# A graph-attention layer over a dense adjacency on Trainium2: the prologue reordered around a joint spread of s1

## The chip, the cores and the metric

The kernel runs on one core of one Trainium2 chip. Times are device microseconds; the kernel before took 993.59 us, the median of three runs from 990.75 to 993.66. Everything below is about one program of about a thousand microseconds, the first hundred of which are a prologue.

## What is computed

```
h   = relu(layernorm(x)) @ W                    # x: 8192 x 128, W: 128 x 128
s1  = h @ a[:128];  s2 = h @ a[128:]
e   = leaky_relu(s1[:, None] + s2[None, :], 0.2)
att = softmax(where(adj > 0, e, -9e15), axis=1) # adj: 8192 x 8192, int32
out = x + elu(att @ h)
```

The softmax is not made entry by entry. exp(leaky_relu(s1 + s2)) is a product of a factor of the row and one of the column, with one pair of factors where s1 + s2 is positive and another where it is negative. So the kernel multiplies two 0/1 masks, "plus" and "minus", with h scaled by the column's factors, and scales the two sums with the row's factors.

## The kernel before

**Main loop.** Rows are handled in 32 pairs of blocks of 128. A pair has four chunks (two row blocks times two halves of the columns' sets). Per chunk ScalarE writes the sign of s1 + s2 (`signs`), VectorE makes edge bytes from the integers of adj (`edges`), combines both (`codes`), transposes and splits them into the masks (`masks`), and TensorE runs 64 products of 128x258, half of them with either mask (`products`, L1075 and L1076). GpSimd issues the loads of adj in the loop. `add_minus`, `finish` and `put_result` on VectorE close a pair. TensorE runs chunk after chunk; a chunk waits for its masks and, at a row block's first half, for the `add_minus` that frees its accumulator.

**Prologue.** x comes in four parts of 16 node blocks, or four groups each (group `gr` = 512 nodes, 16 groups in all). For each part VectorE takes the statistics (`variances`, L642 to L652), ScalarE the root (`root`), VectorE the inverse root (`inverse_roots`). Each group is then normalised by ScalarE (`normalise`, four activations) or GpSimd (L390 and L393, groups 2, 3, 6, 7, 10, 11, 14, 15), transposed by TensorE (L1041) into one of four PSUM banks `work`, and evacuated with the relu and a column sum by ScalarE (L481) or VectorE (L671, groups 11, 13, 15).
- `s2_along(i)` (L996) and `s1_along(i)` (L1005) multiply part i with W a2 and W a1, spread over 32 rows. s2 is copied to a row (`s2_rows`, L487), turned to columns (`s2_turn`, L737), its maximum is spread over the partitions (`largest_spread`, `s2_shifts`, L727 and L730), and the exponentials give the column factors `bexp` and `bscaled` (L539 to L544). s1 of a part is turned (`s1_turn`, L709), spread to the partitions by TensorE (`s1_spread`, L1016) and copied (`s1_copy`, L716), one part after the other, each waiting for the one before. `constants` (L745 to L749) and L584, L585 make the row factors.
- Then h of each group is made (`h_group`, L1032), scaled with the two factors by VectorE (`scaled_factors`, L887, two operations) into a ring of four buffers, rounded to a 16-bit high part by ScalarE (`high_parts`, L534), and the low part is the difference (L335), on GpSimd, and for w = 1 of the groups in `LOW_DVE` = (0, 2, 4, 14) on VectorE (`low`). `scaled_factors(gr)` waits for the low parts of group gr - 4, `h_group(gr)` for `scaled_factors(gr - 4)`.
- Beside this the four chunks of the first pair are made (`first_edges`, L757), and TensorE runs their products group by group as the low parts come (`first_products`), in two rounds of eight groups: row block 0 with group gr, row block 1 with group gr - 4.

Each engine's queue is written out by hand as a list of these calls, and this order is what the change touches. Semaphores order the engines among each other; a queue stands still at a wait.

## Time and profile before

| | us |
|---|---|
| median of the runs (range) | 993.59 (990.75 to 993.66) |
| the profiled execution | 992.82 |
| its span, first to last instruction | 990.8 |
| TensorE busy | 955.6 |
| VectorE busy | 876.3 |
| ScalarE busy | 640.8 |
| GpSimd busy | 729.5 |

PE is TensorE (PEld its weight loads), DVE VectorE, ACT ScalarE, POOL GpSimd. PEclk is the granted clock of TensorE as a share of 2.4 GHz. The timeline rows give start and duration in us, the engine, the line of the kernel, the operation, and in brackets how long the engine was idle ahead of it and what ended that. Duration and distance to the next start differ by some hundredths, as operations of one engine overlap at their ends. Where a row stands for several operations (x4), the duration is that of all.

### The profile page before, as it was taken

Reading aid. Unit: us, or ns where it says so; the run is one execution under the profiler, and the core shown is the slowest. Engines: PE = TensorE matmul, PEld = TensorE weight load, DVE = VectorE, ACT = ScalarE, POOL = GpSimd, SP = SyncE. Lnnn points to the kernel's source line nnn. Section 1 sums busy time; section 2 is a strip of 40 time slices with the busy share of each in tenths; the row PEclk is TensorE's granted clock in tenths of the full one; section 3 lists DMA queues with packets and bytes.
Section 4 is the critical chain, followed back from the end, with each engine's and each line's share of the span. In section 5 each row is a group of like instructions: output and inputs, shape, how many; then the busy total and the mean of one; then the engine's idle time right before and its main releaser. Section 6 shows DMA issues by size and latency. Waiting matters only on the chain.

```text
span 990.8 us, 24322 instructions
## 1 busy us (share of the span) xinstructions
PE 955.6 (96%) x8489; PEld 837.6 (85%) x8613; DVE 876.3 (88%) x1187; ACT 640.8 (65%) x814; POOL 729.5 (74%) x1028
## 2 busy tenths in 40 slices
PE   4878999999999999999999999999999999999997
PEld 3467888888888888888888888888888888888886
DVE  7799998899888988898899888988998889889984
ACT  5867677666666776666666776666667766666670
POOL 5359987768787877777887768778877877778800
PEclk9999999999999999999999999999999999999999
DMA  7455688879987888889888779888988988898820
GB/s 250 187 193 213 232 316 321 309 264 329 344 304 254 337 313 311 302 296 330 300 318 296 298 276 347 296 316 292 342 291 295 329 304 290 306 346 298 295 106 16
DMA packets 92605, 281.43 MB, mean 284 GB/s; under 512 B 48432, under 2 KB 56752, under 8 KB 60848
## 3 DMA queue, kind: packets, MB, share of 16 engines
q0 software_dynamic: 76800, 251.84, 69.8%
q1 hardware_dynamic: 15792, 29.44, 8.0%
q8 instruction: 6, 0.10, 0.0%
q14 instruction: 7, 0.06, 0.0%
HBM read 276.89 MB, written 4.19 MB: 284 GB/s over the span
## 4 chain that ended last, share of the span: by engine, by line
PE 90%; DVE 5%; issue 1%; POOL 1%; ACT 1%; DMA 1%; SPq 0%; DVEq 0%
PE acc_plus L1075 45%; PE acc_minus L1076 44%; POOL uv L335 1%; DVE uv L642 1%; PE work L1032 1%; DMA uv<-in_x_dram 1%; DVE hn L887 0%; DVE edge L770 0%; DVE plus L790 0%; DVE code L780 0%; SPq L277 0%; DVE uv L335 0%; PE acc_minus L996 0%; DVE uv L709 0%; ACT uv L534 0%
## 5 line engine op out<-in xcount | busy, mean ns | idle before, releaser
L1075 PE MATMUL acc_plus<-uv,plus 128*128 128x258 f16 x4096 | 905.4, 274 | 8.6 <-POOL uv L335 7.7
L1076 PE MATMUL acc_minus<-uv,minus 128*128 128x258 f16 x4096 | 905.2, 274 | 0.0
L271 POOL DMA_DIRECT2D raw<-in_adj_dram x960 | 664.9, 715 | 173.2 <-DVE edge L770 132.1
L430 ACT ACTIVATE code<-s2row,s_now 128x1024 int8<-128x1024 f32 x480 | 508.7, 1136 | 63.7 <-DVE plus L790 62.7
L1075 PEld LDWEIGHTS acc_plus<-uv,plus 128*128 128x128 fp8e4 x4096 | 401.7, 98 | 58.8 <-POOL uv L335 9.4
L1076 PEld LDWEIGHTS acc_minus<-uv,minus 128*128 128x128 fp8e4 x4096 | 401.7, 98 | 49.0
L770 DVE TENSOR_SCALAR edge<-raw 128x4096 uint8<-128x4096 int32 x124 | 280.4, 2303 | 9.2 <-issue 9.1
L790 DVE STREAM_TRANSPOSE plus<-code 128x1024 uint32<-128x1024 uint32 x128 | 159.4, 1245 | 56.8 <-PE acc_minus L1076 51.9
L780 DVE SCALAR_TENSOR_TENSOR code<-code,edge 128x1024 uint32<-128x1024 uint32 x128 | 157.2, 1228 | 8.0
L460 ACT ACTIVATE hn<-hn 128x256 f32<-128x256 f32 x32 | 13.3, 417 | 206.5 <-DVE hn L834 206.5
L795 DVE TENSOR_SCALAR minus<-plus 128x1024 uint32<-128x1024 uint32 x128 | 89.9, 702 | 4.4
L450 ACT ACTIVATE scaled_plus<-acc_plus,a_now 128x258 f32<-128x258 f32 x64 | 29.9, 467 | 45.6 <-PE acc_minus L1076 45.6
L805 DVE SCALAR_TENSOR_TENSOR both<-acc_minus,a_minus,scaled_plus 128x258 f32<-128x258 f32 x64 | 30.7, 479 | 11.0 <-ACT scaled_plus L450 11.0
L430 ACT ACTIVATE code<-s2row,s1bias 128x1024 int8<-128x1024 f32 x32 | 35.1, 1138 | 0.0
L335 POOL TENSOR_TENSOR uv<-hn,uv 128x512 f16<-128x512 f32 x14 | 18.9, 1377 | 3.8 <-ACT uv L534 3.8
L1041 PEld LDWEIGHTS work<-ident,hn 128*128 128x128 f32 x64 | 10.8, 200 | 12.4 <-ACT hn L474 9.6
L808 DVE TENSOR_TENSOR uv_more<-both 128x129 f32<-128x129 f32 x64 | 18.9, 295 | 2.2
L830 DVE SCALAR_TENSOR_TENSOR hn<-uv_more,rscale,hn 128x128 f32<-128x128 f32 x64 | 19.7, 349 | 1.1
L1041 PE MATMUL work<-ident,hn 128*128 128x128 f32 x64 | 13.9, 384 | 5.4 <-ACT hn L474 4.8
L390 POOL TENSOR_TENSOR hn<-uv 128x512 f32<-128x512 f32 x8 | 8.3, 1041 | 14.1 <-DVE uv L664 11.0
L335 POOL TENSOR_TENSOR uv<-uv_more,uv 128x512 f16<-128x512 f32 x8 | 14.9, 1880 | 3.4 <-ACT uv L534 3.4
L642 DVE BATCH_NORM_STATS2 uv<-uv 128x6 f32<-128x128 f32 x64 | 12.8, 277 | 4.0 <-DMA uv<-in_x_dram 4.0
(117 smaller groups left out, 308.3 us busy)
## 6 DMA issues: line engine op xcount, KB each, us to landing
raw<-in_adj_dram POOLq DMA_DIRECT2D x960, 256.0 KB, 4.6
raw<-in_adj_dram SPq DMA_DIRECT2D x64, 128.0 KB
raw<-in_adj_dram SPq DMA_DIRECT2D x32, 256.0 KB
uv<-in_x_dram SPq DMA_DIRECT2D x16, 256.0 KB, 5.5
hn<-in_x_dram SPq DMA_DIRECT2D x32, 128.0 KB, 3.7
out_dram<-hn SPq DMA_DIRECT2D x32, 128.0 KB, 4.2
w_sb<-in_L_gnn_W_dram SPq DMA_DIRECT2D x1, 64.0 KB, 3.2
a_sb<-in_L_gnn_a_dram SPq DMA_DIRECT2D x2, 0.5 KB, 3.2
```

The source lines that it names most:

```text
L271: eng.dma_start(raw_rows[q][32 * g:32 * g + 32, s, :], adj_view[g, q // 2, 2 * (q % 2) + s, n, :, :, :]).then_inc(landed, 16)
L335: return eng.tensor_tensor(lo, uv32[gr % UVR][w], hi, ALU.subtract)
L430: act.activation(code[:, slot, s * CC:(s + 1) * CC], s2row[:, h * CC:(h + 1) * CC], ACT.Sign, bias=bias).then_inc(signs_ready, 1)
L450: act.activation(scaled_plus[:, par, :], acc_plus[par][:, 0:2 * R], ACT.Copy, scale=a_now[:, par:par + 1]).then_inc(plus_scaled, 1)
L770: dve.tensor_scalar(edge[:, :, 2 * s2 * CC:(2 * s2 + 2) * CC].rearrange("p h (s c) -> p s h c", c=CC), raw_rows[q].rearrange("p s (h c) -> ...
L780: dve.scalar_tensor_tensor(code_words[slot], code_words[slot], TWO4, edge_words[slot], ALU.bitwise_xor, ALU.bitwise_and).then_inc(code_rea ...
L790: dve.transpose(plus[:, slot, :].rearrange("p (t s a) -> p s t a", s=NS, a=32), code_words[slot].rearrange("p (s t b) -> p s t b", s=NS, b ...
L795: dve.tensor_scalar(minus[:, slot, :], plus[:, slot, :], SIGN4, 1, ALU.bitwise_and, ALU.logical_shift_right).then_inc(masks_ready, 1)
L805: dve.scalar_tensor_tensor(both[:, par, :], acc_minus[par][:, 0:2 * R], a_minus[:, bass.ds(b, 1)], scaled_plus[:, par, :], ALU.mult, ALU.a ...
L1041: ins = pe.transpose(work[gr % 4][:, P * k:P * (k + 1)], hn[:, gr % 4, k, :], ident[:, :])
L1075: pe.matmul(acc_plus[par][:, 0:2 * R], plus8[slot][:, gr % NT, k, :], uv[:, j, 0:2 * R], **ends)
L1076: ins = pe.matmul(acc_minus[par][:, 0:2 * R], minus8[slot][:, gr % NT, k, :], uv[:, j, UW:UW + 2 * R], **ends)
```

## The change

- **Queues.** The lists of calls of ScalarE, VectorE and TensorE for the prologue are rewritten. ScalarE's loop over groups becomes a list. `first_edges(0)` moves from between the evacuations to after `s2_largest`, `column_means` from among the scaled factors to between `s2_turn(2)` and `s2_turn(3)`, the last part of the bound on W behind `evacuate(15)`, and `s2_rows(2)` and `(3)` behind `bscaled`.
- **s1.** Parts 1 to 3 are turned one by one into columns of their own, in different PSUM banks, and then spread by one `s1_spread((1, 2, 3))` and copied by one `s1_copy((1, 2, 3))`. `s1_along(3)` stands behind the first products.
- **s2.** `s2_turn` reads PSUM and not the row that ScalarE copied; `s2_rows` waits for it.
- **GpSimd** normalises a group with four tensor_scalar over 128 elements (multiply and add, both factors per partition) where it had two tensor_tensor over 512.
- **VectorE** evacuates groups 9 and 10 too, and makes the low parts (w = 1) of groups 0, 9, 11, 13, 14, 15. The statistics take one operation less per part. The spreading of W a goes to ScalarE (`spread_wa`), and so do the row factors (`row_factors`, two Relu and two Exp).

```diff
-        s1_ps = acc_plus[1]
+        s1_ps = [acc_plus[1], acc_plus[1], acc_minus[1], acc_plus[1]]
         misc_ps = acc_minus[1]
         mean_ps = acc_minus[1][:, 0:F]
         max_ps = acc_minus[1][:, F:2 * F]
         s1b_ps = acc_minus[1][:, 512 - NS * NB:512]
+        HB = 4
...
-        DVE_EVACS = (11, 13, 15)
-        LOW_DVE = (0, 2, 4, 14)
+        DVE_EVACS = (9, 10, 11, 13, 15)
+        LOW_DVE = (0, 9, 11, 13, 14, 15)
...
-            for i, gr in enumerate(POOL_GROUPS):
-                def along(row):
-                    return ln[:, row, NQ * gr:NQ * gr + NQ].rearrange("p (g o) -> p g o", o=1)\
-                        .to_broadcast([P, NQ, F])
-
+            for gr in POOL_GROUPS:
                 pool.wait_ge(rstd_ready, gr // GP + 1)
                 if gr >= 4:
                     pool.wait_ge(turned, gr - 3)
-                pool.tensor_tensor(hn[:, gr % 4, :, :], x_sb[:, gr // GP, :, gr % GP, :], along(7), ALU.mult)\
-                    .then_inc(scaled, 1)
-                pool.wait_ge(scaled, i + 1)
-                pool.tensor_tensor(hn[:, gr % 4, :, :], hn[:, gr % 4, :, :], along(3), ALU.add)\
-                    .then_inc(hn_pool, 1)
+                for g in range(NQ):
+                    b = NQ * gr + g
+                    ins = pool.tensor_scalar(hn[:, gr % 4, g, :], x_sb[:, gr // GP, g, gr % GP, :], ln[:, 7, b:b + 1],
+                                             ln[:, 3, b:b + 1], ALU.mult, ALU.add)
+                ins.then_inc(hn_pool, 1)
...
-                act.wait_ge(s2_mm, i + 1)
+                act.wait_ge(s2_turned_parts, i + 1)
...
+            def spread_wa():
+
+                act.wait_ge(pe_weights, 3)
+                act.activation(wa_rep[:, :, :], misc_ps[:, 128:130].rearrange("p (i o) -> p i o", o=1)
+                               .to_broadcast([P, 2, 32]), ACT.Copy).then_inc(wa_ready, 1)
+
             root(0)
-            for gr in range(G):
-                if gr not in POOL_GROUPS:
-                    normalise(gr)
-                if gr % GP == 1 and gr // GP + 1 < XP:
-                    root(gr // GP + 1)
-                if gr == 4:
-                    act.wait_ge(weights_step, 4)
-                    act.activation(small[:, 3:4], small[:, 2:3], ACT.Sqrt, scale=float(F)).then_inc(bound_root, 1)
-                if gr >= 2 and gr - 2 not in DVE_EVACS:
-                    evacuate(gr - 2)
-                if gr in (10, 14):
-                    s2_rows(gr // 4 - 2)
+            normalise(0)
+            normalise(1)
+            spread_wa()
+            root(1)
+            evacuate(0)
+            evacuate(1)
+            normalise(4)
+            evacuate(2)
+            normalise(5)
+            evacuate(3)
+            root(2)
+            evacuate(4)
+            normalise(8)
+            evacuate(5)
+            evacuate(6)
+            normalise(9)
+            root(3)
+            evacuate(7)
+            evacuate(8)
+            normalise(12)
+            normalise(13)
+            s2_rows(0)
+            evacuate(12)
+            act.wait_ge(weights_step, 3)
+            act.activation(small[:, 3:4], small[:, 2:3], ACT.Sqrt, scale=float(F)).then_inc(bound_root, 1)
             act.wait_ge(minus_one, 1)
-            act.activation(small[:, 12:13], small[:, 7:8], ACT.Exp)
-            for gr in (G - 2, G - 1):
-                if gr not in DVE_EVACS:
-                    evacuate(gr)
+            act.activation(small[:, 11:12], small[:, 7:8], ACT.Exp)
+            evacuate(14)
+            s2_rows(1)
             act.wait_ge(s1bias_ready, 1)
             act.wait_ge(s2_copied, 2)
-            signs(0, 0, (0,))
-            s2_rows(2)
-            s2_rows(3)
-            signs(0, 0, (1, 2))
+            signs(0, 0, (0, 1, 2, 3))
...
-                act.wait_ge(s1bias_ready, XP)
+                act.wait_ge(s1bias_ready, 2)
...
+            def row_factors():
+
+                act.wait_ge(s1col_ready, 1)
+                for i in range(2):
+                    act.activation(zmax[:, i, :], s1col[:, :], ACT.Relu, scale=(2 * i - 1) * (1.0 - ALPHA),
+                                   bias=small[:, 18 + i:19 + i]).then_inc(zmax_ready, 1)
+                act.wait_ge(zmax_ready, 2)
+                act.activation(a_plus[:, :], zmax[:, 0, :], ACT.Exp, scale=-1.0).then_inc(aexp_ready, 1)
+                act.activation(a_minus[:, :], zmax[:, 1, :], ACT.Exp, scale=-1.0).then_inc(aexp_ready, 1)
...
-            signs(0, 0, (3,))
+            s2_rows(2)
             act.wait_ge(bscaled_ready, 1)
             act.activation(bexp[:, :, :], bexp[:, :, :], ACT.Copy, scale=FP16_TOP).then_inc(bexp_ready, 1)
 
+            s2_rows(3)
             high_parts(0)
...
             s1_columns()
             high_parts(8)
+            row_factors()
             signs(0, 3, (0, 1))
...
-            act.wait_ge(s2_step, 5)
-            act.activation(a_plus[:, :], zmax[:, 1, :], ACT.Exp).then_inc(aexp_ready, 1)
-            act.activation(a_minus[:, :], zmax[:, 2, :], ACT.Exp).then_inc(aexp_ready, 1)
...
-                dve.tensor_tensor(ln[:, 5, part], m2_e, m2_o, ALU.add)
+                dve.scalar_tensor_tensor(ln[:, 5, part], m2_e, F * EPS, m2_o, ALU.add, ALU.add)
                 after(dve.tensor_tensor(ln[:, 0, part], mean_e, mean_o, ALU.add))
-                dve.tensor_scalar(ln[:, 5, part], ln[:, 5, part], 1.0 / F, EPS, ALU.mult, ALU.add)
                 after(dve.scalar_tensor_tensor(ln[:, 6, part], ln[:, 4, part], 0.25, ln[:, 4, part],
-                                               ALU.mult, ALU.mult))
-                dve.tensor_tensor(ln[:, 1, part], ln[:, 6, part], ln[:, 5, part], ALU.add).then_inc(var_ready, 1)
+                                                 ALU.mult, ALU.mult))
+                dve.scalar_tensor_tensor(ln[:, 1, part], ln[:, 5, part], 1.0 / F, ln[:, 6, part],
+                                         ALU.mult, ALU.add).then_inc(var_ready, 1)
...
-            def weights_end():
-
-                dve.wait_ge(ones_ready, 1)
+            def weights_largest():
+
                 dve.wait_ge(pe_weights, 3)
-                for i in range(2):
-                    ins = dve.tensor_scalar(wa_rep[:, i, :], ones[:, 0:32], misc_ps[:, 128 + i:129 + i], None,
-                                            ALU.mult)
-                ins.then_inc(weights_step, 1)
                 dve.reduce_max(small[:, 2:3], misc_ps[:, 256:256 + F], AX.X).then_inc(weights_step, 1)
...
-            def s1_copy(i):
-
-                dve.wait_ge(s1_spread_mm, i + 1)
-                dve.tensor_copy(by_quarter(s1bias[:, :, :].rearrange("p b s -> p (b s)"), i),
-                                by_quarter(s1b_ps, i)).then_inc(s1bias_ready, 1)
+            def s1_copy(parts):
+
+                dve.wait_ge(s1_spread_mm, 2 if parts[0] else 1)
+                dve.tensor_copy(by_quarter(s1bias[:, :, :].rearrange("p b s -> p (b s)"), parts),
+                                by_quarter(s1b_ps, parts)).then_inc(s1bias_ready, 1)
...
-                dve.wait_ge(s2_copied, i + 1)
+                dve.wait_ge(s2_mm, i + 1)
                 if i == 0:
                     wait_normalised(dve, GP - 1)
                 dve.transpose(s2_turned[:, 16 * i:16 * (i + 1), :].rearrange("p (t k) a -> p t k a", k=NK),
-                              s2row[:, 512 * i:512 * (i + 1)].rearrange("p (t b k) -> p t k b", b=32, k=NK))\
+                              s2_ps[i % 2][:, :].rearrange("p (t k b) -> p t k b", b=32, k=NK))\
...
-            def constants():
-
-
-                dve.wait_ge(s1col_ready, 1)
-                dve.tensor_scalar(zmax[:, 0, :], s1col[:, :], small[:, 1:2], None, ALU.add).then_inc(s2_step, 1)
-                dve.wait_ge(s2_step, 3)
-                dve.tensor_scalar(zmax[:, 1, :], zmax[:, 0, :], 1.0 - ALPHA, 0.0, ALU.mult, ALU.min)\
-                    .then_inc(s2_step, 1)
...
+            variances(0)
+            inverse_roots(0)
+            weights()
+            for i in range(1, XP):
+                variances(i)
+                inverse_roots(i)
+            evacuate((9,))
+            evacuate((10,))
+            s2_turn(0)
+            evacuate((11,))
+            s1_turn(0)
+            weights_largest()
+            evacuate((13,))
+            s2_turn(1)
+            evacuate((15,))
+            s1_copy((0,))
+            bound()
+            s2_turn(2)
+            column_means()
+            s2_turn(3)
+            s2_largest()
+            first_edges(0)
+            s2_shifts()
...
+            codes(0, 0)
             dve.wait_ge(bscaled_ready, 1)
             scaled_factors(0)
-            codes(0, 0)
+            masks(0, 0, first=True)
+            s1_turn(1)
+            low(0)
+            scaled_factors(1)
             s1_turn(2)
-            low(0)
-            masks(0, 0, first=True)
-            scaled_factors(1)
-            column_means()
-            s1_copy(2)
+            scaled_factors(2)
+            first_edges(1)
             s1_turn(3)
-            scaled_factors(2)
             scaled_factors(3)
-            low(2)
-            s1_copy(3)
+            codes(0, 1)
+            s1_copy((1, 2, 3))
             scaled_factors(4)
-            codes(0, 1)
-            low(4)
             scaled_factors(5)
...
             scaled_factors(10)
-            constants()
+            low(9)
             scaled_factors(11)
             scaled_factors(12)
+            low(11)
             codes(0, 3)
             scaled_factors(13)
             masks(0, 3)
             scaled_factors(14)
+            low(13)
             scaled_factors(15)
             low(14)
+            low(15)
             edges(1, 0)
...
+                    pe.wait_ge(s2_turned_parts, i - 1)
...
-                if i:
-                    pe.wait_ge(s1_transposed, i)
+                if i == 2:
+                    pe.wait_ge(s2max_ready, 1)
+                elif i:
+                    pe.wait_ge(s1_transposed, i - i // 3)
...
-            def s1_spread(i):
-
-                pe.wait_ge(s1_transposed, i + 1)
-                if i:
-                    pe.wait_ge(s1bias_ready, i)
+            def s1_spread(parts):
+
+                pe.wait_ge(s1_transposed, parts[-1] + 1)
                 pe.wait_ge(ident_ready, 2 + NQ * NQ)
                 for g in range(NQ):
-                    ins = pe.matmul(by_quarter(s1b_ps, i)[:, g, :], sel[:, g, :, :].rearrange("p q a -> p (q a)"),
-                                    s1_turned[:, :, 0], start=True, stop=True)
+                    ins = pe.matmul(by_quarter(s1b_ps, parts)[:, g, :], sel[:, g, :, :].rearrange("p q a -> p (q a)"),
+                                    s1_turned[:, 4 * NS * parts[0]:4 * NS * (parts[-1] + 1), 0], start=True, stop=True)
...
-                if gr == GP + 2:
-                    pe.wait_ge(weights_step, 4)
-
-                if gr == 9:
+                if gr == 7:
+                    pe.wait_ge(wa_ready, 1)
+                    s2_along(0)
+                if gr == 11:
+                    s2_along(1)
                     s1_along(0)
-                if gr == 11:
-                    s1_spread(0)
-                if gr in (7, 11, 15):
-                    s2_along(gr // GP - 1)
+                if gr == 13:
+                    pe.wait_ge(weights_step, 3)
+                    s1_spread((0,))
+                if gr == 15:
+                    s2_along(2)
             s2_along(3)
             h_group(0)
+            largest_spread()
+            h_group(1)
             s1_along(1)
-            h_group(1)
-            largest_spread()
             h_group(2)
-            pe.wait_ge(s2max_ready, 1)
-            s1_spread(1)
             s1_along(2)
             h_group(3)
-            s1_spread(2)
-            s1_along(3)
...
-                    if gr == 1:
-                        s1_spread(3)
+                    if gr == 0:
+                        s1_along(3)
+                    if gr == 2:
+                        s1_spread((1, 2, 3))
                 if first == 0:
                     pe.wait_ge(mean_step, 2)
-                    pe.wait_ge(s1bias_ready, XP)
+                    pe.wait_ge(s1bias_ready, 2)
```

## Rows read from the trace of the kernel before

**Rows 1.** The page: busy time of the engines, and VectorE's group of edge operations
```profile
PE 955.6 (96%) x8489; PEld 837.6 (85%) x8613; DVE 876.3 (88%) x1187; ACT 640.8 (65%) x814; POOL 729.5 (74%) x1028
...
L770 DVE TENSOR_SCALAR edge<-raw 128x4096 uint8<-128x4096 int32 x124 | 280.4, 2303 | 9.2 <-issue 9.1
```
**Rows 2.** Busy time by stretch; columns as in the first line
```profile
core 0: us, PE busy (x) PEld busy (x) DVE busy (x) ACT busy (x) POOL busy (x), PEclk, DMA share, GB/s
...
90.00:105.00 15.00, 11.24 (x70) 8.09 (x69) 14.96 (x15) 11.31 (x18) 14.30 (x10) 0.77 0.35 145
...
200.00:400.00 200.00, 200.00 (x1820) 178.28 (x1848) 180.12 (x219) 130.89 (x156) 156.68 (x225) 1.00 0.84 305
```
**Rows 3.** The chain of waits that ended last: start, us, what
```profile
110.72 0.28 PE acc_plus L1075
...
983.75 0.12 PE acc_minus L1076
```
**Rows 4.** Timeline of VectorE, normalisation and first edges
```profile
16.98 0.95 DVE L686 TENSOR_SCALAR wa_rep<-uv,acc_minus 128x32 f32<-128x32 f32 x2 [0.36 <-issue]
...
27.13 0.90 DVE L649 TENSOR_SCALAR uv<-uv 128x16 f32<-128x16 f32 x1
...
34.00 2.45 DVE L757 TENSOR_SCALAR edge<-raw 128x4096 uint8<-128x4096 int32 x1
```
**Rows 5.** Timeline of GpSimd, from the start to the last normalisation
```profile
1.67 2.47 POOL L379 COPY uv<-ident 128x32 f32<-128x32 f32 x16
10.03 1.04 POOL L390 TENSOR_TENSOR hn<-uv 128x512 f32<-128x512 f32 x1 [5.90 <-DVE uv L664]
11.15 1.04 POOL L393 TENSOR_TENSOR hn<-hn,uv 128x512 f32<-128x512 f32 x1
...
34.37 2.96 POOL L393 TENSOR_TENSOR hn<-hn,uv 128x512 f32<-128x512 f32 x1
```
**Rows 6.** Timelines of TensorE and ScalarE, from the last s2_along to bscaled
```profile
40.43 1.06 PE L996 MATMUL acc_minus<-hn_t_high,wa_rep 128*32 128x512 f32 x8 [1.10 <-DVE hn_t_high L671]
...
38.26 1.28 ACT L506 ACT_TABLE_LOAD   x1
...
41.27 1.08 ACT L487 ACTIVATE s2row<-acc_plus 128x512 f32<-128x512 f32 x1
...
47.34 0.42 ACT L544 ACTIVATE bscaled<-bexp,small 128x128 f32<-128x128 f32 x1
```
**Rows 7.** Timeline of VectorE, from s2_shifts to the masks of the loop's first chunk
```profile
46.22 0.23 DVE L730 TENSOR_SCALAR small<-small 128x2 f32<-128x2 f32 x1
...
51.85 1.34 DVE L335 TENSOR_TENSOR uv<-hn,uv 128x512 f16<-128x512 f32 x1
...
56.37 1.28 DVE L899 TENSOR_SCALAR uv<-uv,colmean 128x128 f32<-128x128 f32 x1
...
60.89 0.73 DVE L335 TENSOR_TENSOR uv<-both,uv 128x512 f16<-128x512 f32 x1
...
86.81 0.24 DVE L745 TENSOR_SCALAR zmax<-s1col,small 128x64 f32<-128x64 f32 x1
87.08 1.17 DVE L747 TENSOR_SCALAR zmax<-zmax 128x64 f32<-128x64 f32 x1
...
100.46 6.41 DVE L770 TENSOR_SCALAR edge<-raw 128x4096 uint8<-128x4096 int32 x2
...
109.44 0.72 DVE L795 TENSOR_SCALAR minus<-plus 128x1024 uint32<-128x1024 uint32 x1
```
**Rows 8.** Timeline of TensorE: the first product, and the first after the last waits
```profile
55.92 0.27 PE L1075 MATMUL acc_plus<-uv,plus 128*128 128x258 f16 x1
...
96.26 0.40 PE L1075 MATMUL acc_plus<-uv,plus 128*128 128x258 f16 x1 [1.19 <-POOL uv L335]
```
**Rows 9.** Timeline of GpSimd: low parts alone and beside VectorE
```profile
51.47 1.16 POOL L335 TENSOR_TENSOR uv<-hn,uv 128x512 f16<-128x512 f32 x1
...
71.90 3.08 POOL L335 TENSOR_TENSOR uv<-scaled_plus,uv 128x512 f16<-128x512 f32 x1 [1.89 <-ACT uv L534]
...
99.95 4.77 POOL L335 TENSOR_TENSOR uv<-uv_more,uv 128x512 f16<-128x512 f32 x2
```
**Rows 10.** Busy time and granted clock of two stretches (columns as in rows 2)
```profile
92.50:95.00 2.50, 0.98 (x8) 0.70 (x8) 2.50 (x4) 2.50 (x5) 2.50 (x2) 1.00 0.50 210
95.00:97.50 2.50, 1.31 (x7) 0.89 (x7) 2.46 (x4) 1.54 (x3) 2.50 (x3) 0.59 0.51 213
```

93 lines of the change are left out of this document (38 added, 55 removed).

## The prediction

> **What bounds the kernel now.** I read the page first: TensorE is busy for 96% of the span [rows 1]. That is an average, so next come the stretches. From 200 to 400 us TensorE is busy for all of its 200 us while VectorE has 10% to spare [rows 2]. The chain of waits is on TensorE's products from 110.72 us on and leaves them only for the last pair, 7 us before the end [rows 3]. The change touches nothing of the loop, so what it can give or take is one thing: when TensorE can start the loop's first chunk, now 110.72 us. Every microsecond by which that start moves moves the end, as long as VectorE, with its 10% of slack, can follow.
>
> Two conditions release that start: TensorE is done with the first pair's products, and VectorE has made the masks of the next chunk (masks(1, 0), whose last operation ends at 110.16 us) and one add_minus of 0.5 us [rows 7]. They come out together, so both queues have to be followed. From 90 to 105 us VectorE is busy for 14.96 of 15 us and GpSimd for 14.30, while TensorE has only 11.24 and a mean clock of 0.77 [rows 2]. So the prologue is held by VectorE and GpSimd, which also get in each other's way, and not by TensorE.
>
> **How they get in each other's way.** VectorE's L335, the subtraction for a low part, took 1.34 us at 51.85 where GpSimd's had begun at 51.47 with 1.16 us [rows 7, 9]: it lies until GpSimd is done, then works for about 0.5. The other way round GpSimd's took 3.08 us at 71.90 under a VectorE edge operation of 2.3 us [rows 9]. The same shows in L899 (1.28 us), in L747 (1.17 us where L745, of the same shape, took 0.24) and in the two L770 of 6.41 us at 100.46, whose mean in the kernel is 2.30 [rows 1, 7]. So in the prologue those operations of VectorE and those of GpSimd run one after the other.
>
> **The change, first half (to s2_shifts).** In the normalisation weights_end goes from between two parts (L686 alone 0.95 us, with the wait and the maximum around it 1.5) [rows 4]. Of that I count 1.1: ScalarE's new hand-written order has root(2) and root(3) behind one more evacuation and normalisation, about 0.4 us each time. The dropped L649 is 0.1 us in a quiet part; its 0.90 at 27.13, under a GpSimd operation, lies before root(3), which will be late by ScalarE's queue anyway, so I count nothing for it [rows 4].
>
> GpSimd's group is now two operations over 512 elements, 1.04 us each, 1.12 apart [rows 5]. Four tensor_scalar over 128 elements take their place; the trace has none. Lower bound: the plain copies of 32 elements, 16 in 2.47 us, 0.15 each; upper bound: 1.12 each, as if the length did not matter. I take 0.3, a quarter of 1.04 plus a start, since that form is nearest: 1.2 us a group for 2.2. The gain is hidden, since TensorE needs the last group only at about 36.8 us and even at the old speed it would be there by 33; this one goes from nothing to a large loss at the upper bound (rival D). In a sentence apart: the Trainium skill (GPSIMD Engine Reference, Engine selection) calls one-input operations roughly line rate and two-input ones about twice as slow; by that the group would be near 1 us, and the sum would not change.
>
> What does count is that first_edges(0) leaves the place where it held GpSimd: it ran at 34.00 for 2.45 us, and GpSimd's last normalisation took 2.96 instead of 1.04 at 34.37 and ended at 37.3 [rows 4, 5]. Behind that came the last transposes, the evacuations with a 1.28 us table load between ScalarE's, and s2_along(3) at 40.43 [rows 6]. Gone are 1.9 us of GpSimd, 1.1 of VectorE and the load (it moves to where ScalarE waits). That is an upper bound of about 3.0; the lower is 0, if TensorE's own queue takes over. It partly does: s2_along(1), s1_along(0) and the wait for s1_turn(0) ahead of s1_spread((0,)) now stand among the transposes of groups 12 to 15. Followed operation by operation this queue gives 37.5 for the last transpose and s2_rows(1) 38.6, so s2_along(3) at 38.7: 1.7 us earlier.
>
> From there to the end of s2_shifts it is 6.0 us now (40.43 to 46.45) [rows 6, 7]. s2_turn reads PSUM and no longer waits for ScalarE's copy of 1.08, and s1_turn(1) moves behind; column_means (0.4) and first_edges(0) (2.3) come in. I get 5.9: s2_shifts ends at **44.6**. ScalarE then has bscaled 1.3 us later, as now (46.45 to 47.76) [rows 6]. The two s2_rows (about 1.05 each) that used to lie ahead now stand behind bscaled and ahead of high_parts(0): low part 0 is ready at about 51.2 and the first product comes at 51.7 for 55.92 [rows 8]. That does not decide, as VectorE is the queue that is full.
>
> **Second half (s2_shifts to the loop).** VectorE needs 63.7 us for it now (46.45 to 110.16) [rows 7]. Changes in what it has to do, undisturbed: constants goes to ScalarE, -0.6; column_means went ahead, -0.4; two of three s1_copy go, -0.25 with their starts; s1_turn(1) comes in, +0.85; two more low parts (six for four, 0.65 from start to start), +1.3. Together +0.9. Changes in what it loses to GpSimd: L899 no longer meets it, -1.0; L747 and its twin, -1.9; the low parts of groups 9, 11, 13 and 15 are off GpSimd, so that it is done before edges(1, 0) and the two L770 take 4.6 instead of 6.41, -1.8 (now GpSimd's last two take 4.77 us beside them [rows 9]); against it the low parts moved to VectorE are of the kind that waits, 0.6 us a piece at worst (1.34 against 0.73 at 60.89 [rows 7]): I count +0.7 for all, as GpSimd is early at some of them. Sum: 63.7 + 0.9 - 1.0 - 1.9 - 1.8 + 0.7 = 60.6. So masks(1, 0) ends at 44.6 + 60.6 = **105.2** for 110.16, and with add_minus the start is 105.8.
>
> TensorE's side: twelve pieces of eight products stand between 96.26 and 110.2, 13.9 us where 96 products of 0.11 are 10.6; the other 3.4 are the clock, granted 0.59 in the stretch from 95.0, that is 1.2 GHz for most of it, after the waits at 92.5 to 96 in which TensorE had little to do [rows 8, 10]. In the new order masks(0, 3), which releases the last eleven, come at about 93, and there are waits before it as now (low parts of groups 11 and 12 by GpSimd): 93 + 9.7 + 3.4 = 106.1. With a start at 106.2 for 110.72 the gain is **4.5 us**. The joint spread of s1 saves TensorE two s1_spread of about 0.9 each, but moves s1_along(3) (2.0) behind the first product; beside VectorE's chain neither counts. row_factors costs ScalarE some 0.9 us ahead of signs(0, 3), which are wanted 8 us later.
>
> The profiled execution took 992.82 us (span 990.8), the runs' median is 993.59: 0.1% apart. 993.6 - 4.5 = **989.1**.
>
> **The rivals.**
> **A, the forecast**, VectorE's queue with fewer collisions, start near 106: 989.1, chance 0.50.
> **B, the cover is better than I count.** Besides the three collisions named, VectorE loses now about 7 us to others and to waits (63.7 less 51.5 of undisturbed work is 12.2, less 4.7). With four fewer low parts on GpSimd at the end, half of that could go: start at 102.5 to 103, time 985.5 to 986. For: GpSimd's 14.30 of 15 us. Against: most of it lies before 90 us, where GpSimd gets two low parts more (groups 2 and 4). Chance 0.16.
> **C, the collisions move instead of going.** The sum of what VectorE and GpSimd must do one after the other hardly falls (two low parts of 1.16 change for two of 0.6). If the new low parts each wait for GpSimd and the excess stays at 12.2, the second half takes 64.6, masks end at 109.2 and the gain is 0.9: 992.7. The Trainium skill (SBUF — State Buffer, SBUF: two separate sides) states such a rule: an operation of VectorE with two SBUF inputs and a GpSimd one that reads SBUF exclude each other for their whole length. L335 at 51.85 agrees with it, with its 1.34 us. Chance 0.24.
> **D, slower: GpSimd's four small operations.** With 1.12 us each a group takes 4.5, the eight groups 35.8 from 10.0 us on, and the last is there at 45.8 instead of the 36.8 at which it is wanted: 9.0 late, 989.1 + 9.0 = 998.1. It eats the gain from 0.98 us an operation and is measurably slower from 1.07. Against it: 128x32 copies in 0.15. Chance 0.08.
> That the change does not do what it says (the order of the queues as written makes another wait, nothing moves): 993.6, chance 0.02.
>
> **The numbers.** A measurement of this kernel can tell about 0.3% from no change, 3.0 us: faster is under 990.6, slower over 996.6. Faster: B and most of A (0.44), 0.60. Same: C but for 0.02, the rest of A, nothing moved, 0.30. Slower: D and a bit of C with runs that scatter by 2.9 us, 0.10. The range from 984.5 to 993.8 takes in A, B and C with their bounds and leaves out D.
>
> **What would show it.** s2_shifts should end at 44 to 45.5, the first product come at 51 to 53, L335 be on VectorE at groups 9, 11, 13, 14, 15 with about 1 us each, edges(1, 0) take 4.6 to 5, the loop's first product come at 106. It is wrong if GpSimd's tensor_scalar are over 0.5 us, if the second half of VectorE still takes 64 us, or if TensorE idles in the loop after 115 us because its lead ran into loads or masks.

## The result and the profile after

| us | before | after |
|---|---|---|
| median of the runs (range) | 993.62 (990.75 to 993.85) | 982.71 (982.54 to 983.88) |
| the profiled execution | 992.82 | 982.67 |
| its span | 990.8 | 981.0 |

The ratio is 0.9899, with a 95% interval from 0.988 to 0.9919: 10.9 us faster, where the forecast was 4.5 with 984.5 as its lowest time. The spans differ by 9.8; the last microsecond lies in the scatter of the kernel before, whose runs span 3 us here and whose medians in the experiments below lie from 992.1 to 993.5.

The page of the kernel after, against [rows 1], and its stretches, against [rows 2, 10] (same columns):
```profile
PE 948.7 (97%) x8473; PEld 832.5 (85%) x8597; DVE 870.5 (89%) x1184; ACT 640.3 (65%) x813; POOL 718.9 (73%) x1042
...
L390 POOL TENSOR_SCALAR hn<-uv 128x128 f32<-128x128 f32 x32 | 14.0, 459 | 12.8 <-DVE uv L684 10.4
```
```profile
35.00:37.50 2.50, 2.01 (x16) 1.15 (x16) 1.83 (x6) 2.41 (x4) 0.00 (x0) 1.00 0.49 170
85.00:87.50 2.50, 1.57 (x8) 1.01 (x8) 2.47 (x3) 1.64 (x3) 1.99 (x2) 0.70 0.51 213
...
90.00:105.00 15.00, 12.53 (x114) 10.84 (x114) 14.67 (x16) 12.42 (x15) 10.42 (x16) 1.00 0.75 243
200.00:400.00 200.00, 200.00 (x1821) 178.26 (x1847) 180.17 (x222) 132.37 (x159) 154.73 (x225) 1.00 0.84 304
```
For comparison, the kernel before in the first of these stretches:
```profile
35.00:37.50 2.50, 2.50 (x14) 2.11 (x11) 1.55 (x2) 0.96 (x3) 2.34 (x1) 0.51 0.50 174
```
The loop is as before (200.00 of 200 us). So the gain lies in its start, as the forecast had it, and the timelines of the kernel after give the milestones (TensorE, then VectorE, then GpSimd, each in order of time):
```profile
35.49 1.07 PE L997 MATMUL acc_minus<-hn_t_high,wa_rep 128*32 128x512 f32 x8 [0.80 <-ACT s2row L486]
...
47.37 0.28 PE L1074 MATMUL acc_plus<-uv,plus 128*128 128x258 f16 x1 [1.36 <-POOL uv L337]
...
85.93 0.35 PE L1074 MATMUL acc_plus<-uv,plus 128*128 128x258 f16 x1 [2.11 <-POOL uv L337]
...
100.95 0.28 PE L1074 MATMUL acc_plus<-uv,plus 128*128 128x258 f16 x1 [2.47 <-DVE both L807]
...
24.88 0.34 DVE L667 TENSOR_TENSOR uv<-uv 128x16 f32<-128x16 f32 x1
...
25.54 0.17 DVE L670 SCALAR_TENSOR_TENSOR uv<-uv 128x16 f32<-128x16 f32 x1
...
27.16 0.17 DVE L684 SCALAR_TENSOR_TENSOR uv<-uv 128x16 f32<-128x16 f32 x1
...
36.61 0.72 DVE L750 STREAM_TRANSPOSE uv<-acc_minus 128x512 f32<-128x512 f32 x1 [0.60 <-PE acc_minus L997]
...
40.06 0.23 DVE L743 TENSOR_SCALAR small<-small 128x4 f32<-128x4 f32 x1
...
88.65 0.68 DVE L337 TENSOR_TENSOR uv<-hn,uv 128x512 f16<-128x512 f32 x1
...
91.22 1.48 DVE L337 TENSOR_TENSOR uv<-uv_more,uv 128x512 f16<-128x512 f32 x1
92.62 4.48 DVE L772 TENSOR_SCALAR edge<-raw 128x4096 uint8<-128x4096 int32 x2
...
99.68 0.70 DVE L797 TENSOR_SCALAR minus<-plus 128x1024 uint32<-128x1024 uint32 x1
...
27.44 3.48 POOL L390 TENSOR_SCALAR hn<-uv 128x128 f32<-128x128 f32 x8 [1.76 <-DVE uv L684]
```

The last inverse root ends at 27.3 (L684), s2_shifts at 40.29 (L743), masks(1, 0) at 100.38 (L797):

| us from the span's start | before | forecast | after |
|---|---|---|---|
| last s2_along starts | 40.43 | 38.7 | 35.49 |
| s2_shifts ends | 46.45 | 44.6 | 40.29 |
| first product | 55.92 | 51.7 | 47.37 |
| masks(1, 0) end | 110.16 | 105.2 | 100.38 |
| loop's first product | 110.72 | 106.2 | 100.95 |
| VectorE, s2_shifts to masks(1, 0) | 63.7 | 60.6 | 60.1 |

Of the 9.8 us, 6.2 are made before s2_shifts ends, where 1.85 was forecast, and 3.6 behind it, where 3.1 was. The first half is the place to explain.

Such milestones scatter between executions. VectorE's statistics of part 1 wait for the load of x, which no edit touches, and begin at 11.14 us in the kernel before and at 10.75 after; over all the profiled executions of this document they begin between 9.75 and 11.41. So differences of a few tenths in the first half prove nothing, and some 0.4 of the 6.2 is not the change's.

The chain of waits of the kernel after, from 27 to 42 us (start, us, what), shows what holds it now:
```profile
27.77 2.80 ACT hn L473 x7
30.57 0.99 ACT s2row L486
31.56 0.51 ACT hn_t_high L480 x2
...
32.18 1.28 ACT L524
...
33.68 0.58 ACT hn_t_high L480 x2
34.26 0.99 ACT s2row L486
...
35.49 1.10 PE acc_minus L997 x8
...
36.61 0.73 DVE uv L750
```
This is ScalarE's hand-written list, without a gap: normalise(12) and (13), s2_rows(0), evacuate(12), the table load L524, evacuate(14), s2_rows(1). Only then does TensorE get the PSUM bank that s2_along(3) writes. GpSimd, done at 30.9, and VectorE are not on it. The chain of the kernel before, over the same stretch, was another:
```profile
29.73 1.04 ACT s2row L487
...
30.80 1.11 DVE uv L737
...
33.82 1.64 PE acc_minus L996 x8
35.46 1.06 PE work L1041 x4
...
37.23 1.02 ACT s2row L487
...
38.28 1.13 DVE uv L737
39.40 0.59 DVE hn_t_high L671 x2
```
It goes twice through ScalarE's copy of s2 and VectorE's turn of that copy, with TensorE's s2_along(1) and transposes between. GpSimd's 2.96 us is not on it. ScalarE stood idle for 1.63 us at 34.9, and its table load at 38.26 [rows 6] lay beside the chain; after, it lies on it.

### The profile page after: what moved, and what is told of

It reads as the page before. It is cut to its first block, busy times and chain, and to the rows that moved or that the text cites. A ratio compares the mean times of both kernels' runs of the same rounds, so it can differ in the third digit from the quotient of the medians.

```text
span 981.0 us, 24297 instructions
## 1 busy us (share of the span) xinstructions
PE 948.7 (97%) x8473; PEld 832.5 (85%) x8597; DVE 870.5 (89%) x1184; ACT 640.3 (65%) x813; POOL 718.9 (73%) x1042
## 4 chain that ended last, share of the span: by engine, by line
PE 89%; DVE 3%; ACT 3%; POOL 2%; issue 1%; DMA 1%; SPq 0%; DVEq 0%; ACTq 0%
PE acc_plus L1074 45%; PE acc_minus L1075 45%; POOL uv L337 2%; ACT hn L473 1%; DMA uv<-in_x_dram 1%; DVE hn L895 0%; ACT uv L558 0%; DVE edge L772 0%; ACT code L429 0%; ACT uv L480 0%; DVE plus L792 0%; DVE uv L663 0%; SPq L279 0%; DVE code L782 0%; DVE uv L337 0%
## 5 line engine op out<-in xcount | busy, mean ns | idle before, releaser
L797 DVE TENSOR_SCALAR minus<-plus 128x1024 uint32<-128x1024 uint32 x128 | 90.4, 706 | 4.4
L390 POOL TENSOR_SCALAR hn<-uv 128x128 f32<-128x128 f32 x32 | 14.0, 459 | 12.8 <-DVE uv L684 10.4
L1082 PEld LDWEIGHTS <-uv 128*128 128x128 f16 x124 | 12.2, 98 | 4.2 <-DVE minus L797 2.7
```

The costliest lines, as they stand in the source:

```text
L797: dve.tensor_scalar(minus[:, slot, :], plus[:, slot, :], SIGN4, 1, ALU.bitwise_and, ALU.logical_shift_right).then_inc(masks_ready, 1)
```

## The experiments

Each is a small edit of the kernel before (names with b_) or after (a_), compared with runs of the kernel before made beside it. "x over after" is the difference of medians against 982.71, whose runs were made at another time.

### The second half: low parts and row factors

**a_low**: the low parts as before.
```diff
-        LOW_DVE = (0, 9, 11, 13, 14, 15)
+        LOW_DVE = (0, 2, 4, 14)
```


> The changed kernel with the low parts of VectorE as before: groups 0, 2, 4, 14 instead of 0, 9, 11, 13, 14, 15. Theory 1 (the second half is VectorE's queue, and taking low parts off GpSimd at the end saves the collision of edges(1, 0), 1.9 us, for 1.3 of own work): the two L772 take about 6.4 us again, the start of the loop is 1 to 2 us later than 100.95. Theory 2 (the places of the low parts are worth nothing, what GpSimd loses at the end it gains at the start): within 0.5 us. Theory 3 (GpSimd becomes late for TensorE in groups 12 and 13, TensorE waits and its clock falls to 1.2 GHz): 3 us or more.

Measured 989.08, ratio 0.9965 (0.9954 to 0.9977), 6.4 over after: the dearest edit of the second half, and more than the 3.6 that half had gained. Timelines of a_low, VectorE, GpSimd, TensorE, and then its stretch:
```profile
92.71 6.41 DVE L772 TENSOR_SCALAR edge<-raw 128x4096 uint8<-128x4096 int32 x2
...
93.77 6.37 POOL L337 TENSOR_TENSOR uv<-uv_more,uv 128x512 f16<-128x512 f32 x2
...
100.19 0.40 PE L1072 MATMUL acc_plus<-uv,plus 128*128 128x258 f16 x1 [4.20 <-POOL uv L337]
```
```profile
100.00:102.50 2.50, 2.31 (x11) 1.64 (x12) 1.51 (x2) 0.37 (x1) 2.50 (x6) 0.50 0.51 121
```
VectorE loses 1.9 us (6.41 for 4.48), as counted. But the price is on the other side: GpSimd, whose low part takes 1.16 alone [rows 9], needs 6.37 for two under VectorE's edge operations; TensorE waits 4.20 for them and then runs at a granted clock of 0.50, that is 1.2 GHz. The masks(1, 0) end 3.8 later than after (104.17), the whole span is 6.9 longer; the difference is TensorE's. I had priced the collision by what VectorE loses and left out that TensorE waits for the loser.

**a_const**: the row factors' three operations go back to VectorE, behind scaled_factors(10).

```diff
-            row_factors()
...
+            act.activation(a_plus[:, :], zmax[:, 0, :], ACT.Exp).then_inc(aexp_ready, 1)
+            act.activation(a_minus[:, :], zmax[:, 1, :], ACT.Exp).then_inc(aexp_ready, 1)
...
+                dve.tensor_scalar(zmax[:, 2, :], s1col[:, :], small[:, 1:2], None, ALU.add).then_inc(s2_step, 1)
...
+            constants()
             low(9)
```


> The changed kernel with the row factors' three operations on VectorE again (constants, ahead of low(9)). Undisturbed they are 0.6 us, with GpSimd's low parts beside them 2.5 in the kernel before. Theory 1: VectorE is the queue that is full, the start of the loop moves by their whole duration, 0.6 to 2.5 us. Theory 2 (VectorE has waits behind them that take it up): under 0.3 us.

Measured 985.21, ratio 0.9932 (0.9916 to 0.9949), 2.5 over after; in the trace edges(1, 0) starts 1.4 later (94.02 for 92.62). One of the three meets GpSimd and takes 1.16 us, as L747 did [rows 7]; with low(9) behind them, which now takes 1.65 for 0.68, they fill 3.0 us where low(9) alone filled 0.6. Some of that comes back, as low(11) no longer meets GpSimd (0.74 for 1.50), and 1.4 is left. The runs' 2.5 is what I had given the removal (0.6, and 1.9 for the collision); the trace, of the fastest of the four runs, has less.

**a_better**: two low parts fewer on VectorE than after, groups 9 and 13 back to GpSimd, which is idle from 92.2 to 95.8 in the kernel after.
```diff
-        LOW_DVE = (0, 9, 11, 13, 14, 15)
+        LOW_DVE = (0, 11, 14, 15)
```


> The changed kernel with the low parts of groups 9 and 13 on GpSimd, which idles 3.5 us from 74.8 and 1.9 us from 87.0 there; VectorE keeps 0, 11, 14 and 15. Theory 1 (VectorE's queue sets the start of the loop, two low parts undisturbed are 1.2 us): the loop starts 1 us earlier than 100.95 and the kernel is 0.7 to 1.2 us faster than the changed one. Theory 2 (GpSimd then comes late for TensorE and VectorE's L797 and edges wait for it, as in a_low): no gain or up to 2 us slower.

Timeline of TensorE in a_better:
```profile
99.72 0.28 PE L1072 MATMUL acc_plus<-uv,plus 128*128 128x258 f16 x1 [2.04 <-DVE both L807]
```
Measured 981.57 (981.45 to 982.04), ratio 0.9889 (0.9874 to 0.9904). The loop starts 1.2 us earlier than after, at 99.72; 0.4 of that lies ahead of s2_shifts, where the edit changes nothing, and 0.9 behind it (59.2 for 60.1). The interval overlaps that of the kernel after, but the two ranges of times don't touch and the trace shows the step, so this is probably the best of all, by 1.1 us. What pays is not "low parts on VectorE" but that GpSimd has none open when VectorE begins the edges.

### The first half: is it the collision of the first edges with GpSimd?

My theory was that first_edges(0), under which GpSimd's last normalisation took 2.96 us [rows 4, 5], was the price in the first half.

**b_edges**: in the kernel before, first_edges(0) moves behind s2_largest.
```diff
-            first_edges(0)
             evacuate((13,))
...
             s2_largest()
+            first_edges(0)
```


> The kernel before with one call moved: first_edges(0) stands behind s2_largest instead of ahead of the last evacuations. Theory 1 (the collision of first_edges(0) with GpSimd's last normalisation held the prologue's first half): GpSimd's last L393 falls from 2.96 to 1.04 us, s2_along(3) starts some 1.9 us earlier than 40.43. But VectorE now has the 2.3 us of edges between s2_largest and s2_shifts, where it only waited some 0.7 us, so s2_shifts ends about where it did (46.5) and first_edges(1) is no later: the end moves by 0 to -1.5 us. Theory 2 (the collision cost nothing that counts, TensorE's queue is next): L393 shortens, s2_along(3) stays within 0.5 us of 40.4, and the kernel is 1 to 2 us slower.

Timelines of b_edges, GpSimd, TensorE, VectorE:
```profile
34.72 1.04 POOL L393 TENSOR_TENSOR hn<-hn,uv 128x512 f32<-128x512 f32 x1
...
38.75 1.06 PE L996 MATMUL acc_minus<-hn_t_high,wa_rep 128*32 128x512 f32 x8 [1.27 <-DVE hn_t_high L671]
...
46.55 0.23 DVE L730 TENSOR_SCALAR small<-small 128x2 f32<-128x2 f32 x1
```
The collision is gone (1.04) and s2_along(3) comes at 38.75, 1.7 earlier: to 0.05 the forecast's 38.7, but by chance, as that had the shorter statistics in it too, and here 0.6 of the 1.7 is an earlier load (part 1's statistics begin at 10.56 for 11.14). Yet s2_shifts ends at 46.8, not earlier than before, as the edges now stand in front of it, and the runs give 993.53 for 992.51, ratio 1.0011 (1.0001 to 1.0021). Alone this edit gives nothing.

**b_stats**: the kernel before with wa_rep made by ScalarE, L649 dropped, and the maximum and the bound on W behind variances(2) and (3).

```diff
-            weights_end()
             variances(2)
-            bound()
+            weights_end()
             inverse_roots(2)
             variances(3)
+            bound()
```


> The kernel before with the shorter chain of statistics alone: W a is spread by ScalarE, the maximum and the bound stand where VectorE waits for the root, and one operation per part is gone (L649). Theory 1 (VectorE's chain to the last rstd held the first half): rstd of part 3 is there at about 27.3 instead of 29.6 us, 2.3 earlier, and s2_shifts and the end follow by 1.5 to 2.3 us. Theory 2 (the rest of the first half is held by GpSimd's collision and by TensorE at half clock): rstd comes 2.3 earlier but s2_shifts moves by under 0.5 us and the end by 0 to 0.5.

Measured 995.41, ratio 1.0032 (1.0014 to 1.0049). The timeline of ScalarE shows a wait that my own edit made, for the maximum that I had moved:
```profile
21.28 0.20 ACT L505 ACTIVATE small<-small 128x1 f32<-128x1 f32 x1 [3.21 <-DVE small L689]
```
So it says nothing on the statistics. **b_both**, the same with b_edges, has the same fault.

> The kernel before with both: the shorter chain of statistics and first_edges(0) behind s2_largest. Theory 1: what the two gave alone adds up, 2 to 4 us. Theory 2 (they cover each other): together they give clearly more than the sum, since only then is TensorE fed without the gap after which its clock falls: s2_along(3) starts near 36 to 37 and the transposes of groups 12 to 15 run at the full clock (about 0.55 us for four, instead of 0.74).

Measured 997.47, ratio 1.0043 (1.0029 to 1.0057).

**b_stats2** leaves the maximum and the bound where they were.

```diff
+                if gr == 1:
+                    act.wait_ge(pe_weights, 3)
+                    act.activation(wa_rep[:, :, :], misc_ps[:, 128:130].rearrange("p (i o) -> p i o", o=1)
+                                   .to_broadcast([P, 2, 32]), ACT.Copy).then_inc(wa_ready, 1)
...
-                dve.tensor_scalar(ln[:, 5, part], ln[:, 5, part], 1.0 / F, EPS, ALU.mult, ALU.add)
```


> b_stats held ScalarE for 3.2 us at the square root of the bound, as the maximum stood behind the statistics of part 2; here the maximum and the bound keep their old places, and only the spreading of W a (to ScalarE) and L649 leave VectorE's chain in the kernel before. Theory 1 (the statistics chain holds the first half): rstd of part 3 ends about 28.0 instead of 29.7 us, s2_shifts and the end follow by 1 to 1.7 us. Theory 2 (the queue behind it is held by ScalarE's row copies and GpSimd): rstd comes 1.5 us earlier, s2_shifts by under 0.7 us, the end by under 0.7.

Measured 991.32 for 992.54, ratio 0.9983 (0.9974 to 0.9992): 1.2 faster. s2_shifts ends at 45.85, 0.6 earlier; the collision stays and has only moved along, 2.97 us at 33.86.

**a_edges**: from the other side, first_edges(0) early in the kernel after, behind the maximum of W.

```diff
             weights_largest()
+            first_edges(0)
...
             s2_largest()
-            first_edges(0)
```


> The changed kernel with first_edges(0) early again, between the maximum of W and evacuate(13). GpSimd's last normalisation ends at 30.9 and VectorE gets there at 31.6, so no collision. Theory 1 (the early place cost by its collision alone): evacuate(13) and (15) come 2.3 and about 1.7 us later, s2_along(3) moves from 35.5 to about 37, but the 2.3 us between s2_largest and s2_shifts are gone for 0.5 of waiting; s2_shifts ends within 0.5 us of 40.3 and the end moves by under 1 us. Theory 2 (the new place is worth it by itself): s2_shifts ends 1.5 us or more later and the end follows.

Measured 983.50, ratio 0.991 (0.9894 to 0.9927), 0.8 over after, within what the runs can't tell from it. GpSimd is done by then, so there is nothing to collide with, and s2_shifts ends at 40.05 for 40.29. The place of the first edges does not carry the first half's gain in either order. It does count behind: in this trace the second half takes 61.75 for 60.1, as codes(0, 0) waits 0.95 for ScalarE's signs and low(0) then meets GpSimd (1.67 for 0.73).

**a_pool**: GpSimd's two tensor_tensor in the kernel after.

```diff
-                for g in range(NQ):
...
-                ins.then_inc(hn_pool, 1)
+                pool.tensor_tensor(hn[:, gr % 4, :, :], x_sb[:, gr // GP, :, gr % GP, :], along(7), ALU.mult)\
+                    .then_inc(scaled, 1)
...
+                pool.tensor_tensor(hn[:, gr % 4, :, :], hn[:, gr % 4, :, :], along(3), ALU.add)\
+                    .then_inc(hn_pool, 1)
```


> The changed kernel with GpSimd's normalisation as before: two operations over 512 elements (1.04 us each, 1.12 apart) for the four of 0.44. A group takes 2.1 us for 1.74. Theory 1 (hidden, as TensorE takes groups 14 and 15 at 32.6 us and GpSimd is done at 30.9): the last group is there at about 31.7 and the end moves by under 0.5 us. Theory 2 (groups 10 and 11 were on the way of evacuate(10) and evacuate(11), and the two-input form holds up VectorE's small operations): 1 us or more slower.

Measured 984.56, ratio 0.9922 (0.9905 to 0.9939), 1.8 over after; s2_shifts ends at 42.5, 2.2 later, and the last inverse root at 28.5, 1.2 later (0.3 of it by a later load). The form that I had put down as hidden matters, and partly by a way that I had not seen. Timeline of VectorE in a_pool:
```profile
20.00 0.90 DVE L675 SCALAR_TENSOR_TENSOR uv<-uv 128x16 f32<-128x16 f32 x1
```
The same operation takes 0.17 in the kernel after, beside the last of GpSimd's tensor_scalar (at 25.54, above), and the two that are held up there take 0.34 (at 24.88) and 0.27 for some 0.19. The Trainium skill (SBUF — State Buffer, SBUF: two separate sides) has an operation of VectorE with two SBUF inputs and one of GpSimd that reads SBUF exclude each other for the whole instruction. The 0.90 agrees, beside a GpSimd operation of 1.11 us that had begun at 19.76. So do the 0.34 and 0.27, beside operations of about 0.5: the shorter the one that holds the way, the shorter the wait. The 0.17 at 25.54 fits less well, as GpSimd's last operation is recorded until 25.67.

### The first half: s2_turn from PSUM, and ScalarE's order

**a_s2row**: in the kernel after, s2_turn reads ScalarE's copy again, with s2_rows(2) and (3) ahead of it as before.
```diff
-                dve.wait_ge(s2_mm, i + 1)
+                dve.wait_ge(s2_copied, i + 1)
...
-                              s2_ps[i % 2][:, :].rearrange("p (t k b) -> p t k b", b=32, k=NK))\
+                              s2row[:, 512 * i:512 * (i + 1)].rearrange("p (t b k) -> p t k b", b=32, k=NK))\
```


> The changed kernel with s2_turn reading the copied row in SBUF again, and s2_rows ahead of it as before (parts 2 and 3 behind the first signs). Theory 1 (reading PSUM is a part of the first half's gain, since the turn takes 0.71 us from PSUM and took 1.11 from SBUF, and the copy of 1.0 us lies between): s2_shifts ends 1.5 to 2.5 us later than 40.3 and the end is 1.5 to 2.5 us later. Theory 2 (the turns lie beside TensorE's queue): under 0.5 us.

Measured 990.99 for 992.51, ratio 0.9987 (0.9978 to 0.9997): 8.3 over after, most of the gain. Timelines of VectorE and TensorE:
```profile
30.56 1.08 DVE L751 STREAM_TRANSPOSE uv<-s2row 128x512 f32<-128x512 f32 x1 [3.03 <-ACT s2row L486]
...
33.28 1.06 PE L1018 MATMUL acc_minus<-uv 128*128 128x16 f32 x8 [2.77 <-DVE small L705]
...
38.30 1.94 PE L998 MATMUL acc_minus<-hn_t_high,wa_rep 128*32 128x512 f32 x8 [1.15 <-DVE hn_t_high L692]
```
ScalarE's copy stands behind normalise(13); VectorE waits 3.03 for it; TensorE waits 2.77 for VectorE at the spread, and s2_along then takes 1.94 where it takes 1.07. s2_shifts ends at 46.0, 5.7 later, though the last inverse root came 1.0 earlier in this execution (26.3). Does the turn from PSUM give that by itself?

**b_turn**: it, alone, in the kernel before.

```diff
-                act.wait_ge(s2_mm, i + 1)
+                act.wait_ge(s2_turned_parts, i + 1)
...
-                dve.wait_ge(s2_copied, i + 1)
+                dve.wait_ge(s2_mm, i + 1)
```


> The kernel before with s2_turn reading PSUM directly and s2_rows waiting for it, nothing else. a_s2row cost 8 us in the changed kernel, so theory 1 (VectorE and ScalarE wait for each other through the row copy, also in the old order): the turns take 0.71 us instead of 1.11, VectorE's idle 2.4 us ahead of turns 2 and 3 goes, s2_shifts ends 2 to 3.5 us earlier than 46.45 and the end follows. Theory 2 (what the copy costs is made by the new order, where the turn of part 0 stands ahead of three things TensorE waits for): s2_shifts ends only about 1 us earlier, the end moves by 0.5 to 1.5 us.

Measured 993.80, ratio 1.0013 (1.0004 to 1.0022), 1.3 slower. VectorE reaches the first edges earlier, where they hold the first of GpSimd's last two operations (timeline of GpSimd):
```profile
33.33 3.09 POOL L390 TENSOR_TENSOR hn<-uv 128x512 f32<-128x512 f32 x1
```
**b_two** (b_stats2 with b_turn) and **b_three** (b_two with b_edges) add them up.

> The kernel before with the edits of b_stats2 and of b_turn together; first_edges(0) keeps its old place. Theory 1 (terms add): the end moves by the sum of the two, within 0.7 us. Theory 2 (the first half is several chains side by side, so that one cut helps little and two help more): more than the sum by 1 us or more, s2_shifts ends under 43 us.

> The kernel before with the edits of b_stats2 and b_turn and, third, first_edges(0) behind s2_largest (b_edges). Alone they gave -1.2, +1.3 and +1.0 us, the first two together nothing, and in both of these VectorE reached first_edges(0) earlier and met GpSimd's last group again (2.97 and 3.09 us for 1.04). Theory 1 (each gain was eaten by the collision, which moved along with VectorE's queue; only with the edges out of the way do the others count): GpSimd's last group has no long operation, s2_along(3) starts at 36.5 to 37.5 us, s2_shifts ends at 43 to 44, the end is 2 to 3.5 us below the kernel before. Theory 2 (the terms just add, and the first half's gain comes from ScalarE's and TensorE's new order): the sum of -1.2, +1.3, +1.0, s2_shifts at 46 or later and the end 0 to 1.5 us above the kernel before.

b_two: 992.89, 1.0001 (0.9992 to 1.001). b_three: 994.66, 1.0012 (1.0003 to 1.0021). The three edits add up (-1.2, +1.3, +1.0 alone, +1.2 together), but to a loss. In b_three the collision is gone, the turn is short and the statistics are shorter, and s2_shifts ends at 48.1, 1.6 later than before. With that the theory that these edits are the gain fell. Its timeline of ScalarE:
```profile
33.65 1.64 ACT L475 ACTIVATE hn<-uv 128x128 f32<-128x128 f32 x4
...
37.40 1.09 ACT L488 ACTIVATE s2row<-acc_minus 128x512 f32<-128x512 f32 x1 [1.53 <-DVE uv L737]
38.51 1.28 ACT L511 ACT_TABLE_LOAD   x1
...
39.91 0.58 ACT L482 ACTIVATE hn_t_high<-work 128x512 f32<-128x512 f32 x1
```
The copy of part 1 now waits for VectorE's turn, and the table load and evacuate(14), which s2_along(3) needs, are queued behind that wait. The new theory: it is ScalarE's order.

**b_four**: b_three with ScalarE's list up to s2_rows(1) rewritten, from root(3) on in the order of the kernel after (groups 9 and 10 still evacuated by ScalarE).
```diff
+            normalise(12)
+            evacuate(10)
+            normalise(13)
+            s2_rows(0)
+            evacuate(12)
             act.wait_ge(minus_one, 1)
             act.activation(small[:, 12:13], small[:, 7:8], ACT.Exp)
...
+            evacuate(14)
+            s2_rows(1)
```


> b_three (shorter statistics, turn from PSUM, edges behind s2_largest: s2_shifts at 48.1, 1.2 us slower than the kernel before) plus ScalarE's new order. In b_three ScalarE normalised group 13 at 33.65 and evacuated group 14 at 39.91, behind the copy that waits for the turn and the table load, and TensorE stood 2.81 us for it. Theory 1 (with the order, the three edits pay): normalise(13) starts at about 31, evacuate(14) at 36 to 37, s2_along(3) at about 37.5 instead of 40.68, s2_shifts ends at 43.5 to 45, the end is 2 to 4.5 us below b_three. Theory 2 (another part, GpSimd's one-operation form or TensorE's order, is needed too): within 1 us of b_three.

Timeline of TensorE in b_four:
```profile
38.13 1.07 PE L1009 MATMUL acc_minus<-hn_t_high,wa_rep 128*32 128x512 f32 x8 [1.55 <-ACT s2row L488]
```
s2_shifts ends at 44.1, 4.0 earlier than in b_three (0.3 of it is there at the last inverse root already), by the order alone; 990.70 for 992.09, ratio 0.9982 (0.9973 to 0.9992). The runs gain less than the milestone because the second half, with the old low parts, takes 65.5 us here and not 63.7: VectorE waits 2.24 for TensorE ahead of the copy of mean_h, where it waited 1.19, and the second operation of masks takes 1.52 for 0.69 once. Against b_stats2's 1.2 the end is hardly better, so the order and the turn show in the first half and not yet in the kernel's time.

**b_act2**: the order alone, the diff of b_four, in the kernel before.

> The kernel before with ScalarE's prologue order alone (the order of b_four, without the turn from PSUM, the shorter statistics and the moved edges). b_four: s2_shifts at 44.1 instead of 48.1 of b_three. Theory 1 (the order only pays once s2_turn does not wait for ScalarE's copy): s2_rows(0) now lies behind normalise(13), VectorE waits for it at s2_turn(0) with s1_turn(0) and evacuate(11) behind, TensorE waits at s1_spread; s2_shifts ends at 47 to 50, the kernel is 0.5 to 4 us slower than before. Theory 2 (the order pays by itself): s2_shifts ends before 45.5 and the end is 1 us or more below.

Measured 1001.02 for 992.29, ratio 1.0086 (1.0073 to 1.01), 8.7 slower, twice the most that I had expected; s2_shifts ends at 54.4. Timelines of VectorE, TensorE, ScalarE:
```profile
34.69 1.08 DVE L750 STREAM_TRANSPOSE uv<-s2row 128x512 f32<-128x512 f32 x1 [5.24 <-ACT s2row L487]
...
36.62 1.89 PE L1029 MATMUL acc_minus<-uv 128*128 128x16 f32 x8 [5.41 <-DVE uv L722]
...
41.46 0.60 ACT L481 ACTIVATE hn_t_high<-work 128x512 f32<-128x512 f32 x1 [6.80 <-PE work L1054]
```
A ring of waits: VectorE for ScalarE's copy, TensorE for VectorE's turn of s1, ScalarE for TensorE's transposes. This and a_s2row are the same fact from two sides: ScalarE's order and the turn from PSUM are worth something only together. The order puts the copies late, which helps the evacuations; the turn from PSUM takes the copies out of VectorE's way.

**a_evac**: in the kernel after, ScalarE evacuates groups 9 and 10.

```diff
-        DVE_EVACS = (9, 10, 11, 13, 15)
+        DVE_EVACS = (11, 13, 15)
...
+            evacuate(9)
             normalise(12)
+            evacuate(10)
             normalise(13)
```


> The changed kernel with groups 9 and 10 evacuated by ScalarE again (two operations of about 0.67 us with the reading of the sum), ahead of and behind normalise(12). Theory 1 (in the changed kernel ScalarE's queue sets the first half: its chain goes through normalise(12), (13), s2_rows(0), evacuate(12), the table load, evacuate(14) and s2_rows(1)): s2_along(3) and s2_shifts come 1.3 us later and the end follows by 1.3, or more if TensorE's gap lets its clock fall. Theory 2 (TensorE's or VectorE's queue has as much to do): under 0.4 us.

Timeline of TensorE in a_evac:
```profile
36.69 1.07 PE L997 MATMUL acc_minus<-hn_t_high,wa_rep 128*32 128x512 f32 x8 [1.47 <-ACT s2row L486]
```
s2_along(3) starts 1.2 later and s2_shifts ends at 41.5, 1.2 later (0.2 of it by a later load): ScalarE's list is the path there. The runs, 983.64 with 0.9904 (0.9889 to 0.9919), can't tell it from the kernel after.

## Why the prediction was wrong

The loop's first product was forecast at 106.2 and came at 100.95. The 5.2 us are 4.3 in the first half, 0.5 in the second and 0.4 on TensorE's side.

- **The bound, and where the gain would lie: held.** Nothing moved in the loop, and the start moved the end one for one: 9.8 us of start, 9.8 of span.
- **The failed step: "s2_along(3) at 38.7", and with it s2_shifts at 44.6.** The gain there is 6.2, not 1.85. It has three terms.
  - Statistics: 1.1 counted. The last inverse root ends at 27.3 for 29.7, 2.35 earlier, 0.4 of it by the earlier load. I had taken 0.4 off the 1.5 of weights_end, and the 0.90 us of L649 for nothing, since root(2) and root(3) would be late by ScalarE's queue. They were not: VectorE waited 0.35 and 0.32 for them, and 0.28 in the kernel before for root(3). So the 1.5 came whole, and the last part's small operations gave 0.5 more: the 0.90 is gone, against 0.34 and 0.27 for two others.
  - From there to s2_along(3): 8.2 for 10.7, 2.6 us less where the forecast left 0.6. I had taken GpSimd's late group for the path and TensorE's own queue for the next. The chains show neither: before, it is ScalarE's copies with VectorE's turns of them, after, ScalarE's list. The table load that I had counted as gone now stands on the path. b_edges removes the collision and nothing else, and gives no time at the end. What brings more is the order of ScalarE's list with the turn from PSUM (b_four against b_three 4.0 at s2_shifts, b_act2 8.7 slower, a_s2row 8.3 over after). A part is TensorE itself: before, 16 transposes took 2.95 and one s2_along 1.71, in stretches where the granted clock fell to 0.81 and 0.51; after, it is 1.00 in every stretch from 30 to 40 us, and they take 2.2 and 1.07. On the chain of before stand 1.64 of that s2_along and 1.06 for four transposes, by my estimate 1.1 more than at the full clock.
  - From s2_along(3) to the end of s2_shifts: 4.8 for 6.0, where I counted 5.9. The turn takes 0.71 from PSUM where it took 1.11 and more from the row in SBUF; I had counted the wait for the copy gone, but not that the turn itself gets shorter. And column_means (0.4), counted as added, runs in VectorE's wait for s2_along(3). Some 0.3 of the 1.1 I can't place.
- **GpSimd's small operations**: 0.3 taken, 0.44 measured (14.0 us for 32), 1.74 a group where I had 1.2 and, in the sentence apart, near 1. Rival D, which decides from 0.98 up, fell. But "the gain is hidden" was wrong too: the two-operation form ends s2_shifts 2.2 later (a_pool).
- **The second half: held in its sum**, 60.1 for 60.6. The edges take 4.48 as forecast (4.6). The terms are less good than the sum: with all else in place, giving the low parts back costs 6.4 us (a_low), as TensorE's last products then wait too, while I counted 1.8 and a cost of 0.7. That is more than the 3.6 of the whole half, so the worths of the edits here don't add up, and I did not resolve which waits make the difference. The six low parts on VectorE take 5.75 together (0.73, 0.68, 1.50, 0.68, 0.68, 1.48), two of them beside GpSimd.
- **TensorE's side: not what decides.** I had it end at 106.1, with 3.4 us of lost clock from 95 us on [rows 10]. The clock does fall after a wait, at 85.93 and with 16 products at half speed, but the last ten pieces then run at 1.00 and TensorE is done at 98.5 and waits 2.47 for VectorE. The masks(0, 3) end at 87.5, and 10.9 us and not 13.1 follow.
- **The rivals.** B (985.5 to 986) had the sign and most of the size, but by another mechanism, collisions that go in the second half; its start at 102.5 to 103 needed some 57 us there, and it took 60.1. C is real where only part of the change is made: b_turn, b_stats2 and b_four each show a collision or its price moved to another place. In the whole change it did not come: GpSimd has no low part left when edges(1, 0) begins, and a_low shows the price where it has.

**What is left between b_four and the whole change.** b_four ends s2_shifts at 44.1 and the kernel after at 40.3, and the two traces place these 3.8 us. 1.7 are there at the last inverse root (29.05 for 27.3), though part 1's statistics begin together (10.72 and 10.75): beside GpSimd's two-operation form three of VectorE's small operations take 0.62, 1.07 and 0.90 in b_four. 0.9 come from there to s2_along(3), where ScalarE has two evacuations more. 1.2 come behind it, where s1_turn(1) (0.9) still stands ahead of s2_shifts. a_pool (2.2) and a_evac (1.2) fit the first two, within the scatter of the loads.

**What stays open.** The joint spread of s1 was not run alone, so no run shows its worth by itself, nor that of the moves of column_means and s1_turn(1). And an edit's worth hangs on the others: ScalarE's order costs 8.7 alone and gives about 3 on top of b_three. So no share of the 10.9 us can be given to each edit.

## What to carry to other kernels

Where queues are written by hand, follow each of them in the new order up to the step that you price, and at each wait ask who is queued behind it; a reordering is one edit, and its pieces tried alone can each be worth nothing or less. Before trusting a milestone to some tenths, look where the load ahead of it arrived. Price a collision of two engines on both of them and on whoever waits for the loser. And when an engine is idle at the end of a stage, as GpSimd is here, give it back some of the moved work (a_better).

## What was not expected of the hardware

- GpSimd: a tensor_scalar of 128x128 with both factors per partition took 0.44 us, a tensor_tensor of 128x512 1.04. A quarter of the elements costs more than four tenths of the time (the operations differ in kind too).
- VectorE: a stream transpose of 128x512 took 0.71 us from PSUM and 1.08 to 1.25 from SBUF. Its reading pattern differs as well: neighbours in PSUM, every fourth element in SBUF, as ScalarE's copy had reordered the row. No run separates the two.
- Single operations of VectorE over 16 elements took up to 0.90 (1.07 in b_four) beside GpSimd's tensor_tensor and 0.17 to 0.34 beside its tensor_scalar.
- Between two edge operations of VectorE back to back, two low parts of GpSimd, 1.16 us alone, took 6.37 (a_low).
